# Graph softmax on dense lines, and accumulators zeroed in bf16

### Which function is being tuned?

```python
def _gat_layer(x, src_f, dst_f, edge_attr_full, W, b, eW, eb, att):
    edge_emb = (edge_attr_full @ eW.T + eb).reshape(-1, HEADS, C)
    xt = x @ W
    x_j = xt[src_f].reshape(-1, HEADS, C) + edge_emb
    x_i = xt[dst_f].reshape(-1, HEADS, C)
    alpha = (jnp.concatenate([x_i, x_j], axis=-1) * att[None]).sum(-1)
    alpha = jax.nn.leaky_relu(alpha, NEG_SLOPE)
    amax = jax.ops.segment_max(alpha, dst_f, num_segments=N)[dst_f]
    ex = jnp.exp(alpha - amax)
    denom = jax.ops.segment_sum(ex, dst_f, num_segments=N)[dst_f] + 1e-16
    a = ex / denom
    out = jax.ops.segment_sum(x_j * a[..., None], dst_f, num_segments=N)
    return out.mean(axis=1) + b

h = jnp.maximum(_layernorm(x, axis=-1), 0.0)
x = x + _L0_gnn_ref(h, src, dst, edge_type_8, ...)   # per-relation messages, summed by destination
h = jnp.maximum(_layernorm(x, axis=-1), 0.0)
x = x + _L1_gnn_ref(h, ...)                          # five such layers, relu between them
```

### Which lines change?

The scan of the destination terms reads `filled` and writes `total`, a contiguous tile in SBUF, where it wrote back into `filled`; the carry step and the sum with the scores then read and write `total`. The loop terms are read interleaved in the maximum and in the subtraction of the maximum; the subtraction now writes them to `running`, which is contiguous and lies in PSUM, and their exponential is taken there. The sum over a run is built in `total` rather than in `running`, and the normalised loop weights end in `total`, after a settled multiplication of the scores, with a small memset that carries the semaphore. TensorE turns the loop weights from `total`. Because `total` shares its bytes with the buffers of the one-hot matrices, their first load now waits until the loop weights are turned (`loops_turned`) rather than until they are made (`loops_ready`). The accumulators are zeroed by products of bf16 zeros, 500 columns for each bank as before, where both operands were fp32.

```diff
@@ -704,7 +704,7 @@
                 if j == 0:
 
                     sp.wait_ge(wcopied, l * HEADS + HEADS)
-                    sp.wait_ge(loops_ready, l + 1)
+                    sp.wait_ge(loops_turned, l * HEADS + HEADS)
                 sp.wait_ge(sums_used, (l + 1) * NG + i * TURN + j + 1)
                 sp.dma_start(onehot[:, j % 2].rearrange("p u e -> p (u e)"),
                              onehot_dram[bass.ds(i * TURN + j, 1)].rearrange("o p s -> (o p) s")
@@ -1116,12 +1116,12 @@
                 for h in range(HEADS):
                     for u in range(G):
                         mm = nc.tensor.transpose(bank(4 + 2 * h + u // 4, P, NG, (u % 4) * NG),
-                                                 filled[0:NG, u * P:(u + 1) * P, HEADS + h], ident[0:NG, 0:NG])
+                                                 total[:, h, u * P:(u + 1) * P], ident[0:NG, 0:NG])
                     mm.then_inc(loops_turned, 1)
                 arrived(wcopied, l * HEADS + HEADS, 0)
                 arrived(loops_copied, l * HEADS + HEADS, 0)
                 for k in range(NBANK):
-                    nc.tensor.matmul(bank(k, P, PER_BANK * ACC), zeros[:, 0:P], zeros[:, 0:PER_BANK * ACC],
+                    nc.tensor.matmul(bank(k, P, PER_BANK * ACC), nothing16[:], zeros[:, 0:BANK // 2].bitcast(BF16)[:, 0:PER_BANK * ACC],
                                      start=True, stop=True)
                 with pe.Fori(0, NIT - 1) as i:
                     add_up(l, i, PE_TURN)
@@ -1552,17 +1552,17 @@
                 dve.wait_ge(fill_in, l * 16 + 16)
                 terms = filled[0:NG]
                 for c in range(HEADS):
-                    order.step(V.tensor_tensor_scan(terms[:, :, c], keep[:], terms[:, :, c], 0.0, ALU.mult, ALU.add))
+                    order.step(V.tensor_tensor_scan(total[:, c, :], keep[:], terms[:, :, c], 0.0, ALU.mult, ALU.add))
                 order.settle()
-                carry(terms[:, GS - 1, 0:HEADS], HEADS, 0, False, 0.0, 0, l)
+                carry(total[:, :, GS - 1], HEADS, 0, False, 0.0, 0, l)
                 for c in range(HEADS):
-                    order.step(V.scalar_tensor_tensor(out=terms[:, :, c], in0=head_run[:], scalar=carry_in[0:NG, c:c + 1],
-                                                      in1=terms[:, :, c], op0=ALU.mult, op1=ALU.add))
+                    order.step(V.scalar_tensor_tensor(out=total[:, c, :], in0=head_run[:], scalar=carry_in[0:NG, c:c + 1],
+                                                      in1=total[:, c, :], op0=ALU.mult, op1=ALU.add))
                 order.settle()
                 for h in range(HEADS):
                     dve.wait_ge(vals_turned, l * HEADS + h + 1)
                     order.step(V.tensor_tensor(scores[:, h, :], ps[0:NG, 2 * h:2 * h + 2, :].rearrange("p k c -> p (k c)"),
-                                               terms[:, :, h], ALU.add))
+                                               total[:, h, :], ALU.add))
                 order.settle()
                 order.link(V.scalar_tensor_tensor(out=scores, in0=scores, scalar=NEG_SLOPE, in1=scores,
                                                   op0=ALU.mult, op1=ALU.max))
@@ -1579,28 +1579,29 @@
                 order.settle()
                 spread_back(running, total, 2, l)
                 order.step(V.tensor_tensor(scores, scores, total, ALU.subtract))
-                order.link(V.tensor_tensor(loops, loops, total, ALU.subtract))
+                order.link(V.tensor_tensor(running, loops, total, ALU.subtract))
                 V.memset(gate2[:], 0.0).then_inc(shifted, 1)
 
                 dve.wait_ge(exp_done, l + 1)
-                order.link(V.tensor_tensor(running, loops, scores, ALU.add))
+                order.link(V.tensor_tensor(total, running, scores, ALU.add))
                 for h in range(HEADS):
-                    order.step(V.tensor_tensor_scan(running[:, h, :], keep[:], running[:, h, :], 0.0, ALU.mult, ALU.add))
+                    order.step(V.tensor_tensor_scan(total[:, h, :], keep[:], total[:, h, :], 0.0, ALU.mult, ALU.add))
                 order.settle()
-                carry(running[:, :, GS - 1], HEADS, 0, False, 0.0, 3, l)
+                carry(total[:, :, GS - 1], HEADS, 0, False, 0.0, 3, l)
                 for h in range(HEADS):
-                    order.step(V.scalar_tensor_tensor(out=running[:, h, :], in0=head_run[:], scalar=carry_in[0:NG, h:h + 1],
-                                                      in1=running[:, h, :], op0=ALU.mult, op1=ALU.add))
+                    order.step(V.scalar_tensor_tensor(out=total[:, h, :], in0=head_run[:], scalar=carry_in[0:NG, h:h + 1],
+                                                      in1=total[:, h, :], op0=ALU.mult, op1=ALU.add))
                 order.settle()
-                spread_back(running, total, 4, l)
+                spread_back(total, total, 4, l)
                 for h in range(HEADS):
-                    order.link(V.tensor_scalar(running[:, h, :], total[:, h, :], 1e-16, None, ALU.add))
-                    order.link(V.reciprocal(running[:, h, :], running[:, h, :]))
-                    last = V.tensor_tensor(loops[:, h, :], loops[:, h, :], running[:, h, :], ALU.mult)
+                    order.link(V.tensor_scalar(total[:, h, :], total[:, h, :], 1e-16, None, ALU.add))
+                    order.link(V.reciprocal(total[:, h, :], total[:, h, :]))
+                    order.step(V.tensor_tensor(scores[:, h, :], scores[:, h, :], total[:, h, :], ALU.mult))
+                    order.settle()
+                    last = V.tensor_tensor(total[:, h, :], running[:, h, :], total[:, h, :], ALU.mult)
                     if h == 1:
                         last.then_inc(loops_ready, 1)
-                    V.tensor_tensor(scores[:, h, :], scores[:, h, :], running[:, h, :],
-                                    ALU.mult).then_inc(weights_ready, 1)
+                    V.memset(gate2[:], 0.0).then_inc(weights_ready, 1)
                 for h in range(HEADS):
                     dve.wait_ge(wturned, l * HEADS + h + 1)
                     V.tensor_copy(slot_vals[:, h, :].rearrange("p (k c) -> p k c", k=2), ps[:, 2 * h:2 * h + 2, 0:NT // 2]
@@ -1835,8 +1836,7 @@
                     place_tile(l, 0, k)
                 arrived(shifted, l + 1)
                 nc.scalar.activation(scores, scores, ACT.Exp)
-                loops = filled[0:NG, :, HEADS:]
-                nc.scalar.activation(loops, loops, ACT.Exp).then_inc(exp_done, 1)
+                nc.scalar.activation(running, running, ACT.Exp).then_inc(exp_done, 1)
                 for k in range(EXP_AT, LEAD):
                     place_tile(l, 0, k)
                 for h in range(HEADS):
```

More of the change, by code:

```diff
@@ L101 @@
 LH = LB // 2
-PER_LAYER = 136
+PER_LAYER = 138
 FILL_ROWS = SL // P // 16
```

### Where does the old version spend its time?

One profiled execution on the slowest core, in us unless ns is written; L12 is line 12 of the kernel. 1 busy time (PEld: TensorE's weight loads), 2 busy tenths in 40 slices (PEclk: granted clock), 3 DMA queues, 4 the chain that ended last, 5 costly groups with the idle time before them and its releaser, 6 DMA issues.

```text
span 7407.5 us, 169604 instructions
## 1 busy us (share of the span) xinstructions
PE 5540.9 (75%) x54847; PEld 4777.2 (64%) x54848; DVE 4650.4 (63%) x15857; ACT 1327.1 (18%) x3093; POOL 5016.0 (68%) x5334
## 2 busy tenths in 40 slices
PE   4655555344444589996799976999968999679997
PEld 3544444344444568885688865788856888568886
DVE  8555554899999764445844457544567444584445
ACT  0000000244444111120111210211101112111111
POOL 0777775777776565776747767657766577674775
PEclk9555555555555689996899977999868999689997
DMA  4222224466666656774567746677655677466775
GB/s 85 64 71 72 71 69 118 136 198 201 200 197 200 196 175 219 235 239 138 169 222 232 238 152 189 201 222 234 218 147 173 221 234 240 137 177 215 232 234 170
DMA packets 895692, 1322.10 MB, mean 178 GB/s; under 512 B 394310, under 2 KB 585312, under 8 KB 893679
## 3 DMA queue, kind: packets, MB, share of 16 engines
q1 hardware_dynamic: 516758, 531.39, 23.0%
q10 hardware_dynamic: 215617, 528.74, 22.3%
q0 software_dynamic: 162656, 253.67, 13.9%
HBM read 1123.94 MB, written 189.31 MB: 177 GB/s over the span
## 4 chain that ended last, share of the span: by engine, by line
POOL 34%; DVE 21%; issue 20%; PE 19%; DMA 4%; DVEq 1%; ACT 0%; SPq 0%; POOLq 0%; ACTq 0%
POOL ring L583 23%; POOL slots L553 11%; DVE mask_wide L1461 9%; PE ps L941 8%; PE ps L919 4%; DVE sj_part L1543 2%; DVE picked_n L1537 2%; PE ps L957 1%; PE ps L1044 1%; DMA hi_hot_n<-hihot_dram 1%; PE ps L950 1%; DVE ps L1598 1%; DMA onehot<-onehot_dram 1%; PE ps L1065 1%; PE ps L1079 1%
## 5 line engine op out<-in xcount | busy, mean ns | idle before, releaser
L583 POOL DMA_INDIRECT ring<-tab,idx_stage x3320 | 3219.5, 970 | 1004.4 <-issue 1002.4
L941 PE MATMUL ps<-h_parts,x_masks 128*128 128x192 bf16 x14000 | 1464.3, 251 | 0.0
L919 PE MATMUL ps<-sums_in,onehot 128*128 128x100 f32 x8320 | 1163.6, 290 | 165.8 <-DVE sums_in L1645 130.6
L1626 DVE TENSOR_TENSOR sums_in<-ea_in_sb,ps 128x256 f32<-128x256 f32 x520 | 219.9, 423 | 1582.5 <-PE ps L919 1230.9
L919 PEld LDWEIGHTS ps<-sums_in,onehot 128*128 128x128 f32 x8320 | 1074.1, 204 | 190.9 <-issue 188.1
L941 PEld LDWEIGHTS ps<-h_parts,x_masks 128*128 128x128 fp8e4 x14000 | 1108.3, 99 | 121.3 <-issue 5.3
L583 POOL DMA_INDIRECT area<-tab,idx_stage x832 | 819.9, 986 | 251.1 <-issue 250.8
L553 POOL DMA_INDIRECT slots<-payload,pos x806 | 799.7, 992 | 235.0 <-issue 223.4
L877 PE MATMUL ps<-nothing 128*128 128x1 bf16 x1407 | 245.8, 175 | 734.1 <-DVE ea_turned L1425 315.3
L941 PE MATMUL ps<-h_parts,last_mask 128*128 128x192 bf16 x7000 | 724.5, 248 | 0.0
L877 PEld LDWEIGHTS ps<-nothing 128*128 128x128 bf16 x1407 | 161.9, 115 | 867.3 <-DVE ea_turned L1425 345.9
(11 more groups left out here) (303 smaller groups left out, 7256.3 us busy)
## 6 DMA issues: line engine op xcount, KB each, us to landing
onehot<-onehot_dram SPq DMA_DIRECT2D x520, 512.0 KB
x_masks<-mask_dram ACTq DMA_DIRECT2D x550, 400.0 KB
last_mask<-mask_dram ACTq DMA_DIRECT2D x275, 400.0 KB
mask_dram<-mask_sb ACTq DMA_DIRECT2D x168, 400.0 KB
lo_hot_n<-lohot_dram SPq DMA_DIRECT2D x260, 256.0 KB
onehot_dram<-area ACTq DMA_DIRECT2D x104, 512.0 KB, 3.4
ring<-tab,idx_stage POOLq DMA_INDIRECT x3320
row_in<-rows_dram SPq DMA_DIRECT2D x75, 704.0 KB
```

What stands on the lines that cost most here:

```text
L583: pool.indirect_dma_start(ring_rows[:, starts[j] + n, :], None, table, bass.IndirectOffsetOnAxis(ap=idx_stage[:, t:t + 1], axis=0),).then_ ...
L919: return nc.tensor.matmul(ps[:].rearrange("p k c -> p (k c)")[:, bass.ds(off, sums_in.shape[1])], onehot, sums_in, start=False, stop=True, ...
L941: mm = nc.tensor.matmul(pe_rows(k), masks_sb[k % MASKS][:, b, :], h_parts[:, :, b, :], start=(b == 0), stop=(b == NB - 1), skip_group_chec ...
L1626: V.tensor_tensor(edge_sums[:, :, :, 0:EF], ea_in_sb[:, q, :].rearrange("p (t f) -> p t f", t=G).unsqueeze(2) .to_broadcast([P, G, HEADS, ...
```

### How long did it take before?

| what | before |
|---|---|
| time, median of 3 runs | 7405.3 us (7400.83 to 7418.59) |
| the profiled execution's own time | 7409.16 us |
| its span | 7407.5 us |
| PE busy | 5540.9 us (75%) |
| DVE busy | 4650.4 us (63%) |
| POOL busy | 5016.0 us (68%) |
| ACT busy | 1327.1 us (18%) |
| mean granted TensorE clock | 0.778 |

### What was expected?

Each layer's softmax was taken as bound by VectorE, with TensorE's zeroing behind it. Terms of 3, 1.1, 0.5 and 3.8 us made 8.4 us a layer, 42 us in five: 7363 us, range 7343 to 7389 in 8 cases of 10.

### What happened to the run time?

The edit saved 0.51% of the run time.

The kernel after took 7370.65 us (median of 6 runs, 7362.86 to 7376.35), the kernel before 7406.67 us beside it (median of 6). The ratio is 0.9949, 95% interval 0.9936 to 0.9962: 0.51% faster by the ratio, 36.0 us by the medians. The span of the profiled execution fell from 7407.5 to 7371.1 us.

A forecast was written before the change was run, and what follows sets the result against it.

The forecast's parts named there:

- Two passes over destination terms: Softmax on VectorE: each pair of passes falls to about 2.5 us, together 3 us a layer, and waiting TensorE follows at once.
- The pass behind the exponential: Softmax sum on VectorE: gains 1.5 us, none counted, because VectorE already waited 2.84 us for TensorE at the next carry.
- The normalising: Last product of loop weights on VectorE: 1.99 to about 1.2 us a head, less 0.2 us settling and memset; 1.1 us both.
- Turning the loop weights: TensorE's turning of the loop weights, now read from contiguous lines: may give 0.5 us more a layer.
- The zeroing: TensorE ahead of the main loop: 7.34 us fp32 to about 2 us bf16; part returns through low clock, 3.8 us counted.
- The gates and gathers: Main loop: TensorE chain for its first turn, then gathers started by gates VectorE's progress opens, so earlier endings are kept.
- The strongest way to the other side: Main loop's start: one-hot load lands late, first groups wait for it and a cold TensorE, 10 us a layer; about 7413 us.

### Why was the prediction right?

The forecast was 7363 us, 42 us less; measured were 7370.65 us, 36.0 us less, and inside the range of 7343 to 7389. The direction and the time were right. The mechanism was right for the softmax and wrong behind the zeroing: the sum of 8.4 us a layer holds one term that was 2 us too small and one that was nearly 4 us too large, and the traces show 6.4 us. The closeness is in part luck, also because 4 of the 36 us stand ahead of the first softmax, where the change touches nothing.

**The main cause is the softmax part.** With all of the change but the bf16 zeroing the kernel took 7367.0 us against 7405.96 us (ratio 0.9943); the whole change gave 0.9949. VectorE's passes over interleaved terms got cheaper, in a stretch where TensorE waited for VectorE. The last product of the main loop came 6.6 us earlier a layer by it; the destination terms alone gave 3.4 us and the loop terms with the normalising alone 3.3 us.

**Two passes over destination terms, 3 us a layer: right.** A pass over 1024 terms that lie 16 bytes apart took about 2.0 us, and a contiguous one 1.22 to 1.28 us. TensorE's wait at the carry behind these passes shrank with them, from 4.05 to 1.07 us in the first layer. With only that part changed the kernel took 7389.17 us against 7405.96 us, and the last product with a one-hot matrix came 3.4 us earlier a layer. The Trainium skill, page "SBUF — State Buffer", section "Door 1: The DMA port swizzle", says that SBUF has 16-byte lines and that each access that goes to a new line pays a penalty; by that, four fp32 terms to a slot are the worst case, as each term read is a line of its own. The trace agrees for the plain two-operand passes (1.98 against 1.22 us), and not for all: a scan took 2.28 us over interleaved terms and over contiguous ones, and ScalarE's exponential of 2048 terms 1.99 us interleaved and 1.90 us contiguous, both in SBUF.

**The pass behind the exponential brings nothing: right.** It fell from 3.80 to 2.29 us, and VectorE's wait for TensorE at the next carry grew from 2.84 to 4.37 us in the first layer. Over five layers the way from the exponential's start to that carry did not get shorter (14.5 us before, 15.4 us after).

**The normalising, 1.1 us for both heads: too small.** The product of loop weights and the new settling and memset were priced rightly, but the pass that adds 1e-16 was left out: it fell from 1235 to 690 ns a head, 1.1 us for both, only because its result moved from PSUM to SBUF. With the loop terms alone changed (destination terms and zeroing as before: 7385.41 us against 7399.85 us) the second head's weights came 2.2 us earlier a layer, the two terms together. The Trainium skill, page "VectorE: DVE Perf Modes", section "Mode 2×_2P — use both read ports for one tensor", says that a pass with one tensor operand in SBUF runs twice as fast even in fp32, and that a pass over two tensors does not. The trace agrees, with a factor of 1.8 for the pass with one tensor, and the two-tensor passes stayed at 1.22 us in PSUM or SBUF. Besides, in that kernel the fp32 zeroing met a higher granted clock in three of five layers and took 5.3 us on average in place of 6.4; why, stays open. The whole softmax part was worth 6.6 us a layer, where the forecast had 4.6.

**Turning the loop weights, 0.5 us: about right.** At full clock one of the 16 transposes took 283 ns with interleaved and 252 ns with contiguous input, 0.5 us in all.

**The zeroing, 3.8 us a layer, 19 us: wrong, and the step that failed.** The forecast priced a shorter zeroing less a slow stretch handed to the picks of source tiles behind it, and took what was left as kept. The size was taken from the first layer (7.34 us), the longest of the five; the zeroing lasted 6.4 us a layer before and 1.6 after. The slow stretch came in part: in three of five layers the granted clock stood at 1.00 (2.4 GHz) while the five products ran, in 1.22 us; in the other two, and in all five with the zeroing alone changed, it stood at 0.50 (1.2 GHz), and at 0.82 to 0.96 in the 10 us behind. That what is left is kept was wrong. The picks need masks, and the groups need one-hot matrices, and behind the zeroing a load of 1.6 MB and two one-hot loads of 512 KB are under way. The 6 us of fp32 zeroing had hidden them. After the change the DMA engines were full in the 10 us behind the zeroing in every layer (share 0.96 to 1.04), and the first turn of the main loop (26 groups) took 189.2 us where it had taken 185.2: 2.4 us more of waiting for loads and 1.5 us more of TensorE's own work. The zeroing alone gave 2.0 us a layer (7397.41 us against 7405.96 us); on top of the softmax part it gave between nothing and about 1 us (last product at 796.2 against 796.0 us). With the 1.6 MB load moved to the third turn's end, the first turn took 186.6 us, and the bf16 zeroing was worth about 3 us a layer (last product at 792.8 against 795.8 us).

**The gates and gathers keep what the first turn has won: right.** The gain was 6.2 us at the start of the second turn and 6.4 us at the last product. The first turn runs at TensorE's pace (busy 180 of 185 us before); the rest is gathers one behind another, started by VectorE's progress in that turn.

**The strongest way to the other side** had the one-hot load landing late and 10 us a layer lost. Loads did land late, but the lengthening of the first turn was 4 us a layer, 2.4 of them waits. The later release of the one-hot load was not the cause: with that release kept and the 1.6 MB load alone moved, the first turn's waits for loads fell from 2.9 to 1.2 us a layer.

### What carries over to other kernels?

Price a shorter pass up to the next wait for another engine: a wait that already stands behind it swallows the gain, and a wait of the other engine at the same point hands it on in full. When a stretch in which an engine needs no data is shortened, look at the loads that were in flight behind it, and move what isn't needed soon. In a change of layout, check every pass whose operand changes its memory, also those where only the destination does.

### What did the runs show of the hardware?

- An fp32 pass that adds a constant to 104 x 1024 elements took 690 ns from SBUF to SBUF and 1235 ns from SBUF to PSUM; the reciprocal took 6.57 us in PSUM and 6.55 us in SBUF.
- Interleaving (16 bytes from term to term) cost the two-tensor passes 0.76 us per 1024 terms, one strided input being enough (1.98 us with only that input strided, 1.99 us with a strided output besides); it cost the scan nothing, ScalarE's exponential 0.08 us per 2048, and a transpose on TensorE 31 ns.
- In the first layer before, the granted clock was 0.51 from 2705 to 2715 us, where the loop weights were turned and the zeroing ran; after, it was 1.00 in all of 2695 to 2715 us. TensorE's pauses ahead of the zeroing were alike in both (0.4 to 1.0 us). In two of five layers the clock fell after the change too, and the zeroing took 2.25 us there; with the zeroing alone changed it was so in all five. No run isolates what decides it.
- In the first layer after, a mask load issued 4.4 us behind the 1.6 MB load took 10.96 us in the chain of waits, and its issue held ScalarE's queue for 1.54 us, where 0.34 us is usual.
